# Biases folded into the weights, routing without scaled weights, and an earlier start for one core of a fused attention and mixture-of-experts block

**Trace summary.** One profiled execution on the slowest core, in us unless ns is written; L12 is line 12 of the kernel. 1 busy time (PEld: TensorE's weight loads), 2 busy tenths in 40 slices (PEclk: granted clock), 3 DMA queues, 4 the chain that ended last, 5 costly groups with the idle time before them and its releaser, 6 DMA issues.

```text
span 1047.3 us, 36218 instructions
## 1 busy us (share of the span) xinstructions
PE 980.3 (94%) x13749; PEld 730.3 (70%) x13749; DVE 858.6 (82%) x1741; ACT 931.9 (89%) x1793; POOL 814.6 (78%) x817
## 2 busy tenths in 40 slices
PE   6878799999999999999999999999999999999886
PEld 4456567777777777777777777777777777777654
DVE  3587688897988889798888979888897988888777
ACT  3899899999898999989899998989999898989765
POOL 3587768778888877888887788888778888889942
PEclk9999899999999999999999999999999999999999
DMA  9134232323223232322333232232323222222100
GB/s 231 29 55 73 52 59 46 58 47 65 50 42 60 55 58 47 65 50 42 57 57 60 45 65 50 43 60 54 61 44 65 50 32 51 44 42 53 33 2 22
DMA packets 319803, 56.91 MB, mean 54 GB/s; under 512 B 288744, under 2 KB 319504, under 8 KB 319632
## 3 DMA queue, kind: packets, MB, share of 16 engines
q1 hardware_dynamic: 319632, 54.59, 27.9%
HBM read 16.81 MB, written 4.19 MB: 20 GB/s over the span
## 4 chain that ended last, share of the span: by engine, by line
PE 55%; POOL 12%; ACT 12%; DVE 10%; issue 9%; DMA 1%; ACTq 0%; POOLq 0%; SPq 0%; DVEq 0%
PE bank L46 17%; PE bank L48 16%; PE bank L47 16%; POOL hidL L888 3%; POOL rstd L869 3%; PE bank L310 3%; PE bank L265 2%; POOL ptL L927 2%; ACT bank L518 2%; ACT vH L558 2%; ACT pt L578 2%; DVE above L824 2%; DVE comb L851 1%; ACT qH L462 1%; POOL prob L933 1%
## 5 line engine op out<-in xcount | busy, mean ns | idle before, releaser
L888 POOL TENSOR_TENSOR hidL<-hid,hidH 128x512 f16<-128x512 f32 x242 | 277.6, 1163 | 17.6 <-ACT hidH L492 17.6
L927 POOL TENSOR_TENSOR ptL<-pt,ptH 128x512 f16<-128x512 f32 x128 | 149.4, 1167 | 104.7 <-ACT pt L578 104.7
L482 ACT ACTIVATE hid<-bank,b1col 128x512 f32<-128x512 f32 x256 | 189.0, 738 | 8.2 <-PE bank L48 8.1
L492 ACT ACTIVATE hidH<-bank,b1col 128x512 f16<-128x512 f32 x256 | 191.8, 749 | 0.0
L46 PE MATMUL bank<-w2H,hidH 128*128 128x128 f16 x1024 | 178.0, 219 | 13.3 <-POOL hidL L888 7.4
L657 DVE TENSOR_TENSOR qL<-bank,qH 128x512 f16<-128x512 f32 x224 | 153.4, 685 | 40.6 <-ACT qH L462 37.2
L462 ACT ACTIVATE qH<-bank 128x512 f16<-128x512 f32 x256 | 159.3, 626 | 28.2 <-PE bank L48 27.3
L48 PE MATMUL bank<-w2H,hidL 128*128 128x128 f16 x1024 | 178.1, 219 | 0.0
L47 PE MATMUL bank<-w2L,hidH 128*128 128x128 f16 x1024 | 178.1, 219 | 0.0
L922 POOL TENSOR_TENSOR x<-x,y_scaled 128x512 f32<-128x512 f32 x114 | 146.0, 1281 | 12.8 <-DVE x L731 12.8
L933 POOL TENSOR_TENSOR prob<-prob,row_inv 128x512 f32<-128x512 f32 x128 | 133.7, 1044 | 15.5 <-DVE row_inv L767 15.5
(11 more groups left out here) (139 smaller groups left out, 3527.3 us busy)
## 6 DMA issues: line engine op xcount, KB each, us to landing
vdH<-vH SPq DMA_DIRECT2D x256, 64.0 KB, 2.3
vdL<-vL SPq DMA_DIRECT2D x256, 64.0 KB, 2.3
x_raw<-in_x SPq DMA_DIRECT2D x16, 256.0 KB, 3.1
ctx_raw<-in_ctx SPq DMA_DIRECT2D x16, 256.0 KB, 3.1
mask_raw<-in_fside_Bx1xSxS SPq DMA_DIRECT2D x32, 128.0 KB, 2.8
out_x<-x SPq DMA_DIRECT2D x16, 256.0 KB, 2.7
qH<-in_L_xattn_Wq SPq DMA_DIRECT2D x1, 512.0 KB, 5.4
qH<-in_L_xattn_Wk SPq DMA_DIRECT2D x1, 512.0 KB, 7.3
```

The lines of the kernel that those rows point to most:

```text
L482: act.activation(hid[:, k % NR, :], bk("hid", g, e, c)[:, :], ACT.Relu, bias=b1col[:, e, c:c + 1]).then_inc(s_relu[c], 1)
L492: act.activation(hidH[:, m % 2, c, :], bk("hid", g, e, c)[:, :], ACT.Relu, bias=b1col[:, e, c:c + 1]).then_inc(s_hid_high[c], 1)
L888: pool.tensor_tensor(hidL[:, m % 2, c, :], hid[:, k % NR, :], hidH[:, m % 2, c, :], ALU.subtract).then_inc(s_hid_low[c], 1)
L927: pool.tensor_tensor(ptL[:, b % 2, :], pt[:, b % 2, :], ptH[:, b % 2, :], ALU.subtract).then_inc(s_pt_low, 1)
```

**Old kernel.**

- time before: 1050.65 us (1050.44 to 1051.08)
- profiled execution, own time: 1048.99 us
- its span: 1047.3 us
- TensorE matmul busy: 980.3 us, 94%
- VectorE busy: 858.6 us, 82%
- ScalarE busy: 931.9 us, 89%
- GpSimd busy: 814.6 us, 78%

**Task.**

```python
def attn(q, k, v, attn_mask, Wq, Wk, Wv, Wo):
    def proj_heads(x, W):
        y = jnp.einsum('bsd,ed->bse', x, W)
        return y.reshape(b, s, num_heads, -1).transpose(0, 2, 1, 3)
    qh, kh, vh = proj_heads(q, Wq), proj_heads(k, Wk), proj_heads(v, Wv)
    scores = jnp.einsum('bhqd,bhkd->bhqk', qh, kh) + attn_mask
    ctx = jnp.einsum('bhqk,bhkd->bhqd', jax.nn.softmax(scores, axis=-1), vh)
    return jnp.einsum('bse,de->bsd', ctx.transpose(0, 2, 1, 3).reshape(b, s, -1), Wo)

def ffn(x, Wg, bg, W1, b1, W2, b2):
    probs = jax.nn.softmax(xf @ Wg + bg, axis=-1)
    w, idx = jax.lax.top_k(probs, 2)
    w = w / jnp.sum(w, axis=-1, keepdims=True)
    comb = jnp.sum(jax.nn.one_hot(idx, E) * w[..., None], axis=1)
    h = jax.nn.relu(jnp.einsum('nd,edh->enh', xf, W1) + b1[:, None, :])
    y = jnp.einsum('enh,ehd->end', h, W2) + b2[:, None, :]
    return jnp.einsum('end,ne->nd', y, comb)

x = x + jnp.tanh(g_xattn[0]) * attn(layernorm(x), ctx, ctx, mask, Wq, Wk, Wv, Wo)
x = x + jnp.tanh(g_ffn[0]) * ffn(layernorm(x), Wg, bg, W1, b1, W2, b2)
```

**Change tried.**

- The bias b1 goes into the weights. The first feature of the second layer norm's output is lifted by 8 (`lift`). TensorE forms b1/8 less the first row of W1, for each expert, in a 32-bit product of `signs` with the rows (b1, first row of W1), spread over all partitions, and VectorE adds it to all 128 rows of W1: the first row becomes b1/8, so that the lift adds b1, and the shift of all rows alike falls out, since a normed row sums to zero. The gate's bias is lessened by 8 times Wg's first row, which the lift adds. The ReLUs of ScalarE then have no bias operand. `b1col` and its transposition go.
- W1 and W2 are split at s = 6, 10, 11, 12 (before: 2, 3, 4, 5).
- `comb`, the routing weights times the gate's tanh, is gone; the scaling of y multiplies by both in one VectorE operation.
- On VectorE the eviction of the Wo product stands ahead of the scaling of y.
- Of the queries, 32-bit copies for GpSimd are made for heads 3, 7, 11, 15 of groups 1 and 2 alone; before, for 32 heads of groups 0 to 2.
- The first matmuls on the two score banks take zeros of `ptH`, not the loaded weights. Wq and Wk are loaded in two halves each, and the products with the first halves wait for these only.
- From expert step 114 on, both low halves of `hid` are made by VectorE from PSUM, with no 32-bit copy; GpSimd makes all the additions to x2.

The waits and semaphores of the new order are left out of the diff, as are changes of names alone.

```diff
@@ -33,9 +33,13 @@
 FIRST, LAST = -GB, B + FFN_LAG + GB + 3
-POOL_HEADS = ((1, 3), (0, 1, 3), (0, 1, 3))
+POOL_HEADS = ((), (3,), (3,))
 STAGED = [(g, h) for g in range(len(POOL_HEADS)) for h in range(H) if h % 4 in POOL_HEADS[g]]
 TAIL = 114
+LIFT = 8.0
+SUM_W1 = (2, 4, 6, 8)
+SPLIT_W = (6, 10, 11, 12)
+AFTER_WEIGHTS = H // 4 + 2 * (C // CW)
@@ -67,7 +71,9 @@
         wgH, wgL = (sb(f"wg{p}", [P, E], F16) for p in "HL")
-        b1col = sb("b1col", [P, E, HC])
+        signs = sb("signs", [2 * E, E])
+        lift = sb("lift", [P, 1])
+        wg_first = sb("wg_first", [P, E])
         b2_halves = sb("b2_halves", [STACK, D], F16)
...
@@ -125,7 +130,7 @@
         wo_raw = q_bytes[1][:, 1024:2048].rearrange("p (c d) -> p c d", c=C)
-        b1_raw = q_bytes[1][0:E * HC, 2048:2048 + P]
+        first_rows = x2hat[0:2 * E, 0:HC, :].rearrange("p c n -> p (c n)")
         wg_raw = q_bytes[1][:, 2176:2176 + E]
...
@@ -198,11 +204,21 @@
-        def y_added(m):
-            return (s_y_add, m + 1) if m < TAIL else (s_y_tail, m + 1 - TAIL)
-        def hid_lowered(m, c):
-            return (s_hid_tail, m + 1 - TAIL) if c == 1 and m >= TAIL else (s_hid_low[c], m + 1)
+        def direct(m, c):
+            return m >= TAIL
+        hid_staged = [(m, c) for m in range(GROUPS * E) for c in range(HC) if not direct(m, c)]
+        relu_at, hid_low_at = {}, {}
+        for c in range(HC):
+            by_pool = by_dve = 0
+            for m in range(GROUPS * E):
+                if direct(m, c):
+                    by_dve += 1
+                    hid_low_at[m, c] = (s_hid_direct[c], by_dve)
+                else:
+                    by_pool += 1
+                    relu_at[m, c] = (s_relu[c], by_pool)
+                    hid_low_at[m, c] = (s_hid_low[c], by_pool)
@@ -237,12 +253,13 @@
                 g, e, c = at
-                return [(s_relu[c], g * E + e + 1), (s_hid_high[c], g * E + e + 1)]
+                m = g * E + e
+                return [hid_low_at[m, c]] if direct(m, c) else [relu_at[m, c], (s_hid_high[c], m + 1)]
             if kind == "y":
...
                 return [(s_wdve, at[0] + 1)]
-            counted = {"b1T": s_b1col, "xT": s_xT_low, "ctxT": s_ctxT_low, "x2T": s_x2T_low,
+            counted = {"shift W1": s_w1_shifted, "xT": s_xT_low, "ctxT": s_ctxT_low, "x2T": s_x2T_low,
                        "logit": s_logit_in, "pickedT": s_pickT_low, "b2 out": s_b2_add}
...
@@ -361,13 +378,14 @@
-            pe.wait_ge(s_load["Wq"], 16)
-            pe.wait_ge(s_load["Wk"], 16)
+            pe.wait_ge(s_mark_zero, 1)
             for b in range(NSCORE):
-                last = pe.matmul(score_bank[b][:, :], wq_raw[:, 0, :], wk_raw[:, 0:4, :].rearrange("p h d -> p (h d)"),
-                                 start=True, stop=True)
+                last = pe.matmul(score_bank[b][:, :], ptH[:, 0, 0:P], ptH[:, 0, :], start=True, stop=True)
             last.then_inc(s_marked, 1)
             for n in range(H // 4):
+                if n % 2 == 0:
+                    pe.wait_ge(s_load["Wq" + "ab"[n // 2]], 16)
+                    pe.wait_ge(s_load["Wk" + "ab"[n // 2]], 16)
                 for freed in take_bank("weights", n):
@@ -384,10 +402,6 @@
                     last.then_inc(s_wpe, 1)
-            for freed in take_bank("b1T", 0):
-                pe.wait_ge(*freed)
-            pe.wait_ge(s_load["b1"], 16)
-            pe.transpose(bk("b1T", 0)[:, 0:E * HC], b1_raw, ident[0:E * HC, 0:E * HC]).then_inc(s_wpe, 1)
             transposes("xT", 0, xhat, (s_ln[0]["rows"], 1), s_xT)
@@ -403,6 +417,19 @@
                     scores(s)
+                if s in SUM_W1:
+                    n = SUM_W1.index(s)
+                    for freed in take_bank("shift W1", n):
+                        pe.wait_ge(*freed)
+                    if n == 0:
+                        pe.wait_ge(s_load["b1"], 16)
+                        pe.wait_ge(s_load["W1first"], 16)
+                        pe.wait_ge(s_signs, 1)
+                    for k in range(2):
+                        e = 2 * n + k
+                        last = pe.matmul(bk("shift W1", n)[:, k * HID:(k + 1) * HID],
+                                         signs[:, e:e + 1].to_broadcast([2 * E, P]), first_rows, start=True, stop=True)
+                    last.then_inc(s_wpe, 1)
                 if within(s - 2, B):
...
@@ -473,14 +499,10 @@
                 m = g * E + e
-                k = m * HC + c
-                act.wait_ge(s_hid, k + 1)
-                if k >= NR:
-                    act.wait_ge(*hid_lowered((k - NR) // HC, (k - NR) % HC))
-                else:
-                    act.wait_ge(*q_low_at[STAGED[k - NR]])
-                act.activation(hid[:, k % NR, :], bk("hid", g, e, c)[:, :], ACT.Relu,
-                               bias=b1col[:, e, c:c + 1]).then_inc(s_relu[c], 1)
+                k = hid_staged.index((m, c))
+                act.wait_ge(s_hid, m * HC + c + 1)
+                act.wait_ge(*(hid_low_at[hid_staged[k - NR]] if k >= NR else q_low_at[STAGED[-1]]))
+                act.activation(hid[:, k % NR, :], bk("hid", g, e, c)[:, :], ACT.Relu).then_inc(s_relu[c], 1)
@@ -489,8 +511,7 @@
                     act.wait_ge(s_y, m - 1)
-                act.activation(hidH[:, m % 2, c, :], bk("hid", g, e, c)[:, :], ACT.Relu,
-                               bias=b1col[:, e, c:c + 1]).then_inc(s_hid_high[c], 1)
+                act.activation(hidH[:, m % 2, c, :], bk("hid", g, e, c)[:, :], ACT.Relu).then_inc(s_hid_high[c], 1)
...
@@ -590,11 +608,17 @@
                     hidden_high(eg, ei, 0)
-                    hidden_relu(eg, ei, 1)
+                    if not direct(eg * E + ei, 1):
+                        hidden_relu(eg, ei, 1)
                     hidden_high(eg, ei, 1)
                 if i == 6 and within(g - 1, GROUPS):
-                    transposed_high("x2T", g - 1, x2tH[:, (g - 1) % 2, :], s_x2T,
-                                    (s_hid, HC * E * (g - 2)) if g >= 3 else None, s_x2T_high)
+                    act.wait_ge(s_x2T, g)
+                    if g == 1:
+                        act.wait_ge(s_lift, 1)
+                    if g >= 3:
+                        act.wait_ge(s_hid, HC * E * (g - 2))
+                    act.activation(x2tH[:, (g - 1) % 2, :], bk("x2T", g - 1)[:, :], ACT.Identity,
+                                   bias=lift[:, :]).then_inc(s_x2T_high, 1)
                 if i == 6 and within(g + 2, GROUPS):
@@ -606,14 +630,14 @@
                     act.activation(tanh_gates[:, :], gates[:, :], ACT.Tanh).then_inc(s_tanh, 1)
-                if s in (2, 3):
-                    act.wait_ge(s_load["W1" + "ab"[s - 2]], 16)
-                    act.activation(flat_w1[0][:, (s - 2) * 1024:(s - 1) * 1024], w1_raw[s - 2], ACT.Copy,
-                                   scale=WS).then_inc(s_wact, 1)
-                if s in (4, 5):
-                    act.wait_ge(s_load["W2" + "ab"[s - 4]], 16)
-                    act.activation(flat_w2[0][:, (s - 4) * 1024:(s - 3) * 1024], w2_raw[s - 4], ACT.Copy,
-                                   scale=WS).then_inc(s_wact, 1)
+                if s in SPLIT_W[:2]:
+                    n = SPLIT_W.index(s)
+                    act.wait_ge(s_w1_shifted, 2 * (n + 1))
+                    act.activation(flat_w1[0][:, n * 1024:(n + 1) * 1024], w1_raw[n], ACT.Copy, scale=WS).then_inc(s_wact, 1)
+                if s in SPLIT_W[2:]:
+                    n = SPLIT_W.index(s) - 2
+                    act.wait_ge(s_load["W2" + "ab"[n]], 16)
+                    act.activation(flat_w2[0][:, n * 1024:(n + 1) * 1024], w2_raw[n], ACT.Copy, scale=WS).then_inc(s_wact, 1)
                 if i == 5 - sooner and within(g + 2, GROUPS):
@@ -660,6 +684,11 @@
                 dve.tensor_tensor(low, bk(name, g)[:, :], high, ALU.subtract).then_inc(count, 1)
+            def hidden_low(m, c):
+                dve.wait_ge(s_hid_high[c], m + 1)
+                dve.scalar_tensor_tensor(hidL[:, m % 2, c, :], bk("hid", m // E, m % E, c)[:, :], 0.0, hidH[:, m % 2, c, :],
+                                         ALU.max, ALU.subtract).then_inc(s_hid_direct[c], 1)
@@ -692,25 +721,12 @@
                 yg, yi = (s - 2 - FFN_LAG) // GB, (s - 2 - FFN_LAG) % GB
-                if within(yg, GROUPS):
-                    m = yg * E + yi
-                    if yi == 0:
-                        dve.wait_ge(s_comb, yg + 1)
-                    if m == 0:
-                        dve.wait_ge(s_wdve, H // 4 + 10)
-                    if m >= 2:
-                        dve.wait_ge(*y_added(m - 2))
-                    dve.wait_ge(s_y, m + 1)
-                    dve.tensor_tensor(y_scaled[:, m % 2], bk("y", yg, yi)[:, :].rearrange("p (t d) -> p t d", t=GT),
-                                      comb[:, yg % 2, :, yi].unsqueeze(2).to_broadcast([P, GT, D]),
-                                      ALU.mult).then_inc(s_scaled, 1)
-                if ph == 6 and within(pg - 1, GROUPS):
```

(128 more changed lines are left out.)

4 lines of the change are left out of this document (removed).

**Forecast.** TensorE was taken to bound the middle, and loads, ScalarE and VectorE the ends. Head 6, filling 5, middle 8 and tail 4 sum to 23 us off, so 1028 us, range 1019 to 1039.

**After the run.**

| | before | after |
|---|---|---|
| time, median of four | 1050.87 us (1050.44 to 1051.08) | 1017.59 us (1016.24 to 1019.08) |
| span of the profiled execution | 1047.3 us | 1014.5 us |
| TensorE matmul busy | 980.3 us, 94% | 976.2 us, 96% |
| VectorE busy | 858.6 us, 82% | 858.9 us, 85% |
| ScalarE busy | 931.9 us, 89% | 865.7 us, 85% |

The account below looks back on a forecast made before the run.

Parts of the forecast that it names:

- the four places: Four stretches of the run: head 6 us off, filling 5, middle 8, tail 4.
- The middle: Eviction of Wo ahead of the scaling of y, and no scaled-weights operation: 8 us off TensorE's 11.3 us wait.
- removed waits come back at the next bank: Danger on the other side: TensorE is already too dense to gain; part of the 1054 us case, slower 0.03.
- this discount: In the middle, 8 us counted off of TensorE's largest wait, 11.3 us over the run, for the Wo eviction.
- the shorter ReLUs: ReLU without a bias tile shortens ScalarE's work, which TensorE hardly waits for; no us counted.
- The tail: Low halves of hid straight from PSUM after one ReLU, adds moved to GpSimd: 4 us off net.
- this deduction: In the tail, 8.3 us of waits give 4 us net, as GpSimd's add of 1.35 us ends the run.
- The filling: From 27 to 110 us, 24 of 32 query copies leave ScalarE, 15 us of its work: 5 us off.
- This third: In the filling, 5 us kept of ScalarE's 15 us, since VectorE and TensorE gain work there.
- a danger on the other side: A denser start brings a longer stretch at a lower granted clock; part of the 1054 us case, slower 0.03.
- The head: Marks on zeros inside the wait for Wk, 3.7 us, plus half the remaining weight products, less extra wait: 6 us off.
- half of what is left of 7.0 us: In the head, about half the remaining weight products' time saved, as half can run before the second half lands.

**Why the prediction was wrong.**

The forecast was 23 us less, 1028 us, with a range down to 1019 us; the kernel took 1017.59 us, a ratio of 0.9684 or 33 us less, just below the range. The direction and the four places were right. Three of four terms were too small and one too large. The main cause of the gain is a wait of TensorE for VectorE in the middle of the run, 0.91 us in each group of eight sequences. Two moves took it away together, the earlier eviction and the end of the scaled weights, and either would nearly have done so alone. The trace is cut below at the 1st, 17th and 128th maximum of the scores, a VectorE instruction that comes once for each of the 128 sequences: the head ends at the 1st, the filling at the 17th, the middle at the 128th, and the tail is the rest.

**The middle, 8 us forecast, 13.7 us measured, is the main cause.** In each group of eight sequences TensorE stood once before a hidden product (`x2tH` with `w1H`), for the PSUM bank of the product with Wo. It had to wait until VectorE had evicted that one. VectorE, before, in its own order (start, length, instruction):

```profile
577.59 1.02 DVE L851 TENSOR_SCALAR comb<-weight,out_scale 128x32 f32<-128x32 f32 x1
578.65 0.69 DVE L704 TENSOR_TENSOR y_scaled<-bank,comb 128x512 f32<-128x512 f32 x1
579.26 0.34 DVE L720 SCALAR_TENSOR_TENSOR x<-bank,out_scale,x_raw 128x128 f32<-128x128 f32 x1
```

and TensorE at the same time, with its wait in brackets:

```profile
579.66 0.39 PE L46 MATMUL bank<-x2tH,w1H 128*128 128x512 f16 x1 [0.75 <-DVE x L720]
```

The Wo eviction (`x`, L720) stood last behind the scaled weights (`comb`, 1.02 us) and the scaling of y (0.69 us). After:

```profile
559.22 0.72 DVE L882 TENSOR_TENSOR weight<-picked,picked_inv 128x96 f32<-128x96 f32 x1
559.86 0.34 DVE L736 SCALAR_TENSOR_TENSOR x<-bank,out_scale,x_raw 128x128 f32<-128x128 f32 x1
560.12 0.73 DVE L747 SCALAR_TENSOR_TENSOR y_scaled<-bank,out_scale,weight 128x512 f32<-128x512 f32 x1
```

and TensorE, with no wait:

```profile
561.19 0.38 PE L50 MATMUL bank<-x2tH,w1H 128*128 128x512 f16 x1
```

The eviction directly follows the routing weights and ends 0.99 us before the product starts; before, it ended 0.06 us ahead. Laid side by side, the two traces' TensorE orders of one group keep their distance except at this product, where the old one falls 0.91 us behind (from 17.56 to 18.47 us); a group of eight took 61.1 us before and 60.2 us after, and 14 such falls make 12.7 us of the 13.7. The granted clock was 1.00 throughout the middle in both. With both the scaled weights put back and the old order restored, the wait was back, 13 times and 10.1 us in all between 200 and 940 us, and the middle took 834.0 us, 12.8 us of the 13.7. Either move alone nearly suffices: with only the old order back the stretch from the 25th to the 128th maximum took 0.2 us more than after, with only the scaled weights back 2.0 us more, with both 11.5 us more. The room after the change says why: the scaling of y, 0.73 us, fits into 0.99 us, the scaled weights with 1.02 us just don't, and both together don't by far.

The prediction had the right wait, 11.3 us in the row of the kernel before, and counted 8 us of it, without a row for the rest; the only reason it names, among the dangers, is that removed waits come back at the next bank. Little did: from 200 to 940 us TensorE waited 2.3 us for the scaling of y (0.2 us before), and the wait for GpSimd's low half stayed at 4.6 us. So the step that failed is this discount. The row itself was short, too: it has 0.75 us a group, where the product came 0.91 us late. The forecast that the shorter ReLUs (0.75 us to 0.65 us) would not matter here was right: 0.9 us is left for them and all else.

Why did `comb`, 32 elements in each partition, take a microsecond? GpSimd's timeline before:

```profile
576.29 2.29 POOL L888 TENSOR_TENSOR hidL<-hid,hidH 128x512 f16<-128x512 f32 x2
```

Its two differences end at 578.58 us, `comb` at 578.61 us. In all 15 groups in which such a difference ran, `comb` took 1.02 to 1.03 us and ended 0.03 to 0.05 us behind it. In the last group, where GpSimd was between two operations, the same instruction took 0.24 us. That GpSimd held it up is read from these 16 places; no run moved GpSimd's work away from it.

**The tail, 4 us forecast, 8.2 us measured.** The prediction took TensorE's wait for low halves, 8.3 us, and kept 4 us net of it, since the additions to x2 would move to the slower GpSimd, which ends the run. The step that failed is this deduction. With the old split put back the tail took 73.3 us and TensorE waited 7.0 us for low halves; with the new one 66.1 us and 1.1 us. GpSimd's additions cost nothing that shows: from TensorE's last product to the end of the last addition it took 2.20 us before and 2.21 us after. VectorE's wait in the tail for ScalarE's high halves (total us, times, longest), before and after:

```profile
DVE hidL L773 <- ACT hidH L492: 7.9, 7, 2.4
```

```profile
DVE hidL L690 <- ACT hidH L514: 1.0, 3, 0.4
```

With the old split put back this wait was 7.4 us. Before, TensorE waited seven times for VectorE's low half, 5.9 us; in four of these, 4.6 us, the low half had itself waited for ScalarE, which made a 32-bit copy ahead of each high half. So the prediction's reason, one ReLU for a low half and not two, was the larger part.

A smaller part is what the prediction took from the 1.02 us mean of VectorE's additions as their price. It is a mixture. Before, VectorE:

```profile
1012.16 1.58 DVE L748 TENSOR_TENSOR x<-x,y_scaled 128x512 f32<-128x512 f32 x1
1013.66 0.68 DVE L773 TENSOR_TENSOR hidL<-hid,hidH 128x512 f16<-128x512 f32 x1
```

and GpSimd:

```profile
1012.04 1.16 POOL L888 TENSOR_TENSOR hidL<-hid,hidH 128x512 f16<-128x512 f32 x1 [1.63 <-ACT hidH L492]
```

The addition has both inputs in SBUF and took 1.58 us while GpSimd's subtraction ran, against 0.68 us at 1024.92 us, when GpSimd was idle, and the next low half on VectorE began only behind it. All six additions that started while GpSimd's 128x512 subtraction ran took 1.0 to 1.6 us and ended 0.54 to 0.55 us behind it. Two of TensorE's waits, 1.0 us, follow directly on such an addition. After, two low halves from PSUM in a row, under a GpSimd addition:

```profile
984.06 1.28 DVE L690 SCALAR_TENSOR_TENSOR hidL<-bank,hidH 128x512 f16<-128x512 f32 x2
```

```profile
983.57 1.27 POOL L965 TENSOR_TENSOR x<-x,y_scaled 128x512 f32<-128x512 f32 x1 [0.17 <-DVE y_scaled L747]
```

They keep their 0.68 us (684 ns over 28 of them). The Trainium skill, page "SBUF — State Buffer", section "Who interferes with whom", says that a VectorE instruction with two SBUF inputs contends with a GpSimd instruction that reads SBUF, and that one with at most one SBUF input does not, outside the two-port modes. The trace agrees with both halves for instructions of this size: 1.58 us beside 0.68 us. Beside a GpSimd instruction on 128 x 4 elements, at 1004.55 us, the addition kept its 0.68 us.

**The filling, 5 us forecast, 7.5 us measured.** The forecast took a third of the 15 us of ScalarE's 32-bit query copies that go. This third is the term that was mis-sized. Engines from the 1st to the 17th maximum (length, then busy and instructions of TensorE, its weight loads, VectorE, ScalarE and GpSimd, granted clock, DMA), before, after, and with the 32-bit query copies back:

```profile
46.29:138.15 91.86, 74.40 (x1085) 53.67 (x1084) 71.52 (x143) 84.94 (x169) 66.05 (x65) 0.96 0.36 64
```

```profile
42.94:127.28 84.34, 74.86 (x1082) 54.70 (x1081) 79.84 (x163) 77.15 (x153) 45.34 (x49) 1.00 0.39 66
```

```profile
44.12:141.39 97.27, 82.81 (x1086) 58.84 (x1085) 73.86 (x147) 85.19 (x169) 65.18 (x65) 0.91 0.34 57
```

ScalarE is busy 91 to 92% of the first two, and its 7.8 us less of work stand beside 7.5 us less of time. Part of that is clock: before, TensorE had a wait and then lost the higher clock.

```profile
120.00:123.00 3.00, 0.76 (x15) 1.00 0.07 20
123.00:126.00 3.00, 1.97 (x26) 0.56 0.24 39
126.00:129.00 3.00, 3.00 (x12) 0.50 0.33 54
129.00:132.00 3.00, 3.00 (x40) 0.80 0.00 0
```

It worked 0.76 of 3 us, then the clock was at 1.2 GHz for most of nine; 3 x 0.44, 3 x 0.50 and 3 x 0.20 make 3.4 us at most. The profiled execution after has a similar thin stretch and kept its clock:

```profile
111.00:114.00 3.00, 1.28 (x27) 1.00 0.58 89
114.00:117.00 3.00, 1.83 (x34) 1.00 0.32 91
```

That leaves at least 4.1 us for work, near the forecast of 5, and up to 3.4 us for the clock, which the forecast held only as a danger on the other side. The run with the copies back shows it from the other end: 4.5 us by work and up to 8.5 us by clock. The later splits of W1 and W2 stayed in place in that run, so nothing of the gain is left for them. Why the clock fell in one run and not in another stays open. The clock part isn't fixed: of five further variants of the changed kernel, each with one or two of its parts undone, four lost the clock near 116 us (0.66 granted over 5 us, 1.7 us), with the filling at 85.8 to 85.9 us, and one did not, with 84.3 us. So the usual gain of the filling is nearer 6 us than 7.5. The changed kernel's own four times stand in two pairs, 1016.24 and 1016.29, 1018.88 and 1019.08. Their mean granted clocks, 0.998 and 0.997, 0.997 and 0.994, do not part them clearly, and only the first was profiled, so the cause of the pairs is open.

**The head, 6 us forecast, 3.4 us measured at the first maximum (3.8 us at the first query product).** The weight products did start 6.0 us sooner, 6.52 us against 12.56 us. But ScalarE's list has the first layer norm ahead of the first eviction of weights:

```profile
13.72 1.65 ACT L527 ACTIVATE xhat<-x_raw,shift,rstd 128x128 f32<-128x128 f32 x4 [11.65 <-POOL shift L905]
15.28 2.02 ACT L546 ACTIVATE aH<-bank 128x512 f16<-128x512 f32 x4
```

```profile
1.36 1.03 PE L383 MATMUL bank<-ptH 128*128 128x512 f16 x2 [1.36 <-POOL ptH L923]
6.52 7.16 PE L392 MATMUL bank<-qH 64*128 64x128 f32 x32 [4.12 <-DMA qH<-in_L_xattn_Wk]
...
22.11 0.58 PE L50 MATMUL bank<-xtH,aH 128*128 128x512 f16 x1 [2.58 <-DVE b_halves L661]
```

The high halves of the weights could not start before 15.28 us, since the normed rows waited for x, whose load came in at 10.2 us, 0.7 us later than before. Then VectorE made low halves without a pause until 21.3 us, and TensorE waited 2.6 us for them. The step that failed is "half of what is left of 7.0 us", the share of the weight products that the halved loads would hide: the products of the first half were ready early and lay there. With Wq and Wk loaded whole, their start moved from 6.52 to 9.93 us and the first query product from 22.11 to 23.26 us, by 1.15 us. That leaves 2.65 us of the 3.8 us for the marks on zeros and the rest, where the forecast had 3.7 us for the marks alone. Moving the layer norm or the load of x was not tried.

**What to carry to other kernels.**

When an engine shows one wait per period, lay the periods of two traces side by side, and list the instructions of the other engine that stand ahead of the one it waits for. Moving one away that is longer than the wait removes the wait (1.02 us against 0.91 us here), moving one that is shorter leaves the difference (0.7 us, which left 0.18), and a second such move brings little more. Count a removed wait of the bounding engine at its full size unless a row shows what would take its place. Before charging a VectorE operation its mean, look whether GpSimd was at work beside the long ones: reading from PSUM took 0.68 us where the SBUF form took up to 1.6 us.

**What was not expected of the hardware.**

- A VectorE instruction on 128 x 32 elements took 1.02 us beside a GpSimd subtraction, 15 times of 15, and 0.24 us without; it ended 0.03 to 0.05 us after GpSimd's.
- ReLU on 128 x 512 from PSUM took 749 ns with a bias tile and 652 ns without, mean of 256 instructions each. The Trainium skill, page "ScalarE: Activation LUTs", section "What ACT_TABLE_LOAD costs", puts some 93 ns on each such operand; the trace has 97 ns.
- With 24 more copies by ScalarE ahead of the 17th maximum, the filling took 4.5 us more for work and up to 8.5 us more for the lower granted clock in the one profiled execution: four stretches with 1.2 GHz in them, where the profiled execution without the copies had none.
- Multiplying y by a scalar and a broadcast weight in one instruction took 743 ns against 684 ns for the weight alone.
